# A routed attention kernel: its loop over sequences written out, one copy of the slot codes, and the calls of each engine in new orders

## The diff under test

The Fori loop of `body` becomes a Python loop, so 28 sequences are written out with constant semaphore values. The codes are copied once from PSUM (scaled by 32768) instead of twice; the one copy is transferred to both sides of `code_pair`, whose rows 32 and 96, set once at the start, hold 32768 and -32768. The last sequence's output products are placed between its last transposes (`project_last`). Each engine's list of calls is in a new order; for instance `scores(b, 7, 2)` moves from the next sequence's list to the end of its own. The calls themselves are the same ones.

```diff
-            with eng.Fori(0, (B - 4) // 2) as i:
+            for i in range((B - 4) // 2):
                 steps(i * 2 + 1, 1, True, True)
                 steps(i * 2 + 2, 0, True, True)
...
-                    sp.wait_ge(code_made, 2 * b + 2)
+                    sp.wait_ge(code_made, b + 1)
+                both = lambda t: t.rearrange("p (o j) -> p o j", o=1).broadcast_to([ND, 2, 2 * N])
...
-                    sp.dma_start(code_pair[64 * h:64 * h + ND, r], code[ND * head:ND * head + ND, par]).then_inc(code_in[r], 16)
+                    sp.dma_start(code_pair[64 * h:64 * h + ND, r], both(code[ND * head:ND * head + ND, par])).then_inc(code_in[r], 16)
...
-                fn(code[:, par, 0, :], p_misc[0:64, :], ACT.Copy, scale=-1.0, bias=1.0).then_inc(code_made, 1)
-                fn(code[:, par, 1, :], p_misc[0:64, :], ACT.Copy, scale=-BIG).then_inc(code_made, 1)
+                fn(code[:, par], p_misc[0:64, :], ACT.Copy, scale=CODE).then_inc(code_made, 1)
...
                 nc.gpsimd.memset(code_pair[:, :, :, :], 0.0).then_inc(zeroed, 1)
+                for n, (row, side, value) in enumerate(((32, 0, CODE), (96, 0, CODE), (32, 1, -CODE), (96, 1, -CODE))):
+                    pool.wait_ge(zeroed, n + 1)
+                    nc.gpsimd.memset(code_pair[row:row + 1, :, side, :], value).then_inc(zeroed, 1)
+                pool.wait_ge(zeroed, 5)
...
+            def project_last(b, par, lo, hi):
+
+                if lo == 0:
+                    pe.wait_ge(out_read, b)
+                    pe.wait_ge(relu_made, HC * b + HC)
+                if hi > HC:
+                    pe.wait_ge(yT_made, HP * b + hi - HC)
+                for n in range(lo, hi):
+                    features, weights = (hT[:, n, :], w2_out[:, n, :]) if n < HC else (yT[:, par, n - HC, :], wo_sb[:, n - HC, :])
+                    last = mm(p_misc[:, 0:256], weights, features, start=(n == 0), stop=(n == HC + HP - 1))
+                if hi == HC + HP:
+                    last.then_inc(out_mm, 1)
...
             def steps(b, par, more, more2):
                 if not first(b):
                     mix_values(b - 1, 4, 1 - par, 10)
-                    scores(b - 1, 7, 2)
                     transpose_probs(b - 1, 10, 5)
...
                 scores(b, 7, 1)
                 if more:
                     project_k(b + 1, 1, 1 - par)
+                scores(b, 7, 2)
...
                 transpose_probs(b - 1, 14, 7)
+                project_last(b - 1, 1 - par, 9, 12)
                 transpose_probs(b - 1, 15, 7)
+                project_last(b - 1, 1 - par, 12, 15)
                 mix_values(b - 1, 7, 1 - par, 16)
+                project_last(b - 1, 1 - par, 15, 16)
...
-            for part in range(3):
-                project_out(B - 1, (B - 1) % 2, part, False)
             transpose_out(B - 1)
```

More of the change, by code:

```diff
@@ L16 @@
 BIG = 1.0e9
+CODE = 32768.0
 EPS = 1.0e-5
@@ L117, in routed_attention_block @@
         posT = sb("posT", [PARTS * 2 * NH, N], bf16)
-        code = sb("code", [64, 2, 2, 2 * N], bf16)
+        code = sb("code", [64, 2, 2 * N], bf16)
         code_pair = sb("code_pair", [128, 4, 2, 2 * N], bf16)
@@ L291, in prologue @@
                 sp.dma_start(x_out[:, 0], x_tok[:, 0:1]).then_inc(x_out_in[0], 16)
-                sp.wait_ge(zeroed, 1)
+                sp.wait_ge(zeroed, 5)
                 replicate(0, 0, 0)
@@ L299, in steps @@
             def steps(b, par, more, more2):
+                place(b, 3, par)
+                place(b, 2, par)
+                replicate(b, 3, par)
+                place(b, 4, par)
+                place(b, 5, par)
+                replicate(b, 4, par)
+                replicate(b, 5, par)
+                place(b, 7, par)
                 if more2:
                     load_ln(b + 2, par)
[L302 to L307, removed]
                 replicate(b, 6, par)
-                place(b, 5, par)
+                place(b, 6, par)
                 replicate(b, 7, par)
                 if more:
+                    replicate(b + 1, 0, 1 - par)
+                    replicate(b + 1, 1, 1 - par)
                     place(b + 1, 0, 1 - par)
[L313 to L316, removed]
                     place(b + 1, 1, 1 - par)
-                    replicate(b + 1, 1, 1 - par)
                     replicate(b + 1, 2, 1 - par)
@@ L382, in transpose_positions @@
                 pe.wait_ge(pos_made, nb + 1)
-                pe.wait_ge(code_made, 2 * nb + 2)
+                pe.wait_ge(code_made, nb + 1)
                 for part in range(PARTS):
@@ L527, in steps @@
                     transpose_probs(b - 1, 12, 6)
+                if more:
+                    positions(b + 1, 1 - par)
                 scores(b, 0, 1)
@@ L532, in steps @@
                 scores(b, 0, 2)
-                if more:
-                    positions(b + 1, 1 - par)
                 scores(b, 1, 0)
+                project_q(b, 3, par)
+                scores(b, 1, 1)
                 if not first(b):
                     transpose_probs(b - 1, 14, 7)
-                project_q(b, 3, par)
-                scores(b, 1, 1)
                 scores(b, 1, 2)
@@ L551, in steps @@
                 scores(b, 2, 1)
-                project_q(b, 4, par)
                 if more:
@@ L555, in steps @@
                 transpose_probs(b, 0, 0)
+                project_q(b, 4, par)
                 scores(b, 2, 2)
-                project_q(b, 5, par)
+                scores(b, 3, 0)
                 transpose_probs(b, 1, 0)
-                scores(b, 3, 0)
                 if more:
                     turn(b + 1, 1)
+                project_q(b, 5, par)
                 mix_values(b, 0, par, 2)
                 scores(b, 3, 1)
-                transpose_probs(b, 2, 1)
                 if more:
                     turn(b + 1, 2)
+                transpose_probs(b, 2, 1)
                 scores(b, 3, 2)
@@ L580, in steps @@
                 transpose_probs(b, 5, 2)
+                project_q(b, 7, par)
+                mix_values(b, 2, par, 6)
                 if not first(b):
                     project_out(b - 1, 1 - par, 0, more)
-                mix_values(b, 2, par, 6)
-                project_q(b, 7, par)
                 transpose_probs(b, 6, 3)
                 scores(b, 5, 0)
-                scores(b, 5, 1)
                 if not first(b):
                     project_out(b - 1, 1 - par, 1, more)
+                    project_out(b - 1, 1 - par, 2, more)
                 transpose_probs(b, 7, 3)
+                scores(b, 5, 1)
                 scores(b, 5, 2)
@@ L593, in steps @@
                     project_k(b + 1, 0, 1 - par)
-                if not first(b):
-                    project_out(b - 1, 1 - par, 2, more)
                 mix_values(b, 3, par, 8)
@@ L598, in steps @@
                     project_q(b + 1, 0, 1 - par)
-                scores(b, 6, 0)
                 if not first(b):
                     transpose_out(b - 1)
+                transpose_probs(b, 8, 4)
+                scores(b, 6, 0)
                 scores(b, 6, 1)
-                transpose_probs(b, 8, 4)
                 if more2:
@@ L607, in steps @@
                 transpose_probs(b, 9, 4)
[L608 to L611, removed]
                 if more2:
@@ L614, in steps @@
                 if more:
+                    project_q(b + 1, 1, 1 - par)
+                scores(b, 7, 0)
+                scores(b, 7, 1)
+                if more:
                     project_k(b + 1, 1, 1 - par)
+                scores(b, 7, 2)
             def finish(b, par):
                 mix_values(b - 1, 4, 1 - par, 10)
-                scores(b - 1, 7, 2)
                 transpose_probs(b - 1, 10, 5)
+                project_last(b - 1, 1 - par, 0, 2)
                 transpose_probs(b - 1, 11, 5)
+                project_last(b - 1, 1 - par, 2, 5)
                 mix_values(b - 1, 5, 1 - par, 12)
                 transpose_probs(b - 1, 12, 6)
+                project_last(b - 1, 1 - par, 5, 7)
                 transpose_probs(b - 1, 13, 6)
+                project_last(b - 1, 1 - par, 7, 9)
                 mix_values(b - 1, 6, 1 - par, 14)
                 transpose_probs(b - 1, 14, 7)
+                project_last(b - 1, 1 - par, 9, 12)
                 transpose_probs(b - 1, 15, 7)
+                project_last(b - 1, 1 - par, 12, 15)
                 mix_values(b - 1, 7, 1 - par, 16)
+                project_last(b - 1, 1 - par, 15, 16)
             body(pe, steps, prologue)
             finish(B, 0)
-            for part in range(3):
-                project_out(B - 1, (B - 1) % 2, part, False)
             transpose_out(B - 1)
@@ L771, in steps @@
             def steps(b, par, more, more2):
+                if not first(b):
+                    exps(b - 1, 14, 0)
                 keep_later(b, 0, 0)
@@ L778, in steps @@
                     exps(b - 1, 14, 1)
+                    keep_yT(b - 1, 6, 1 - par)
                     exps(b - 1, 15, 0)
```

(155 more changed lines are left out.)

## The computation

```python
# x: 32 sequences x 256 tokens x 128; 16 heads of 64, 4 key/value heads, 4 nodes, top 2
xn = layernorm(x)
q, k, v = xn @ wq, xn @ wk, xn @ wv                 # k, v repeated for 4 heads each
tk_vals, tk_idx = top_k(xn @ wr, 2)                 # per token and head, among 4 nodes
tk_w = softmax(tk_vals)
member = one_hot(tk_idx, 4).sum(-2) > 0
pos = cumsum(member, axis=tokens) - member          # a token's place within its node
for n in range(4):
    c, s = cos(pos[..., n]), sin(pos[..., n])
    qr, kr = q * c + rotate_half(q) * s, k * c + rotate_half(k) * s
    scores = where(causal & member[key, n], qr @ kr.T * D ** -0.5, -1e9)
    outs.append(softmax(scores) @ v)
y = (tk_w[..., None] * take(outs, tk_idx)).sum(nodes) @ wo
h = relu((xn @ Win + bin_)[..., None] * W1 + b1)    # 64 units, 16 inner features each
ffn = (einsum(h, W2) + b2) @ Wout + bout
out = x + y + ffn
```

## The kernel as it stood

| | |
|---|---|
| time, median of three runs | 2527.05 us (2525.53 to 2529.64) |
| time of the profiled execution | 2528.39 us |
| its span | 2526.6 us |
| instructions | 66590 |
| TensorE busy | 2301.6 us (91%) |
| VectorE busy | 2022.2 us (80%) |
| ScalarE busy | 2242.8 us (89%) |
| GpSimd busy | 1748.9 us (69%) |
| idle of TensorE in the first 60.00 us | 38.8 us (21.19 us busy) |
| idle of TensorE in the last 46.60 us (from 2480.00 us) | 13.5 us (33.12 us busy) |
| chain that ended last | PE 48%, ACT 18%, issue 14%, DVE 14% |
| DMA packets of instructions | 402, 4.69 MB |

### Profiler output for the unedited kernel

How to read it: one execution, slowest core, us unless ns; L and a number is a source line. 1 busy time by engine, 2 the same in 40 slices (tenths; PEclk the granted TensorE clock), 3 DMA queues, 4 the chain that set the end, 5 groups by cost and what they waited for, 6 DMA issues and landing times.

```text
span 2526.6 us, 66590 instructions
## 1 busy us (share of the span) xinstructions
PE 2301.6 (91%) x17506; PEld 1452.8 (57%) x17506; DVE 2022.2 (80%) x5459; ACT 2242.8 (89%) x6757; POOL 1748.9 (69%) x1803
## 2 busy tenths in 40 slices
PE   3899899998989999899998999989899998999997
PEld 2565565565656555566555565556566555666555
DVE  6789787888878888788887877978788887888974
ACT  3899899898989989899898998989899898999995
POOL 3777677776667767677676776767677676777773
PEclk9999999999999999999999999999999999999998
DMA  5222222222222222222232322222222223232220
GB/s 141 66 53 68 60 68 68 61 57 63 68 65 63 62 60 60 68 68 64 50 72 60 71 60 60 62 64 64 68 68 54 68 60 69 63 68 57 66 65 14
DMA packets 85298, 161.98 MB, mean 64 GB/s; under 512 B 21440, under 2 KB 47936, under 8 KB 84896
## 3 DMA queue, kind: packets, MB, share of 16 engines
q1 hardware_dynamic: 84896, 157.30, 27.0%
HBM read 14.61 MB, written 4.19 MB: 7 GB/s over the span
## 4 chain that ended last, share of the span: by engine, by line
PE 48%; ACT 18%; issue 14%; DVE 14%; POOL 1%; DVEq 1%; ACTq 1%; POOLq 0%
PE p_sum L440 10%; PE p_alt L440 9%; PE p_pt L468 5%; PE p_pt L457 5%; PE p_misc L483 3%; DVE merged L1030 3%; PE p_qk L408 3%; ACT cs L697 2%; DVE probs L1067 2%; PE p_qk L409 2%; ACT hT L703 2%; DVE prod_q L1019 2%; PE p_sum L448 2%; ACT later L710 2%; DVE neg_max L1038 2%
## 5 line engine op out<-in xcount | busy, mean ns | idle before, releaser
L1374 POOL TENSOR_SCALAR scaled<-exp,recip,wslot 128x128 f32<-128x128 f32 (+1 forms) x1024 | 504.7, 502 | 681.1 <-DVE recip L1046 681.1
L1356 POOL TENSOR_TENSOR prod_k<-k_sb,pair_cs 128x1024 f32<-128x1024 f32 x256 | 605.3, 2365 | 19.6 <-ACT k_sb L739 19.3
L1038 DVE TENSOR_REDUCE neg_max<-merged 128x4 f32<-128x1024 f32 (+1 forms) x512 | 474.1, 942 | 2.2
L440 PE MATMUL p_sum<-rot 64*128 64x256 f32 (+1 forms) x2048 | 426.1, 495 | 0.0
L440 PE MATMUL p_alt<-rot 64*128 64x512 f32 (+1 forms) x2048 | 417.2, 486 | 0.0
L1365 POOL TENSOR_TENSOR rot<-prod_q 128x512 f32<-128x512 f32 x256 | 325.9, 1273 | 25.9 <-DVE prod_q L1019 20.2
L1019 DVE TENSOR_TENSOR prod_q<-p_qk,pair_cs 128x1024 f32<-128x1024 f32 x256 | 311.3, 1216 | 36.9 <-PE p_qk L409 33.7
L1365 POOL TENSOR_TENSOR rot<-prod_k 128x512 f32<-128x512 f32 x256 | 325.7, 1272 | 18.7
L468 PE MATMUL p_pt<-probsT,v_sb 128*64 128x256 f32 (+1 forms) x2048 | 228.4, 345 | 118.8 <-ACT probsT L734 90.9
L457 PE MATMUL p_pt<-cst,probs 128*128 128x128 f32 x1536 | 271.0, 286 | 42.1 <-DVE probs L1067 28.4
L734 ACT ACTIVATE probsT<-p_pt 128x384 f32<-128x384 f32 x512 | 246.9, 482 | 68.4 <-PE p_pt L457 67.5
(11 more groups left out here) (155 smaller groups left out, 5015.7 us busy)
## 6 DMA issues: line engine op xcount, KB each, us to landing
pair_cs<-cs SPq DMA_DIRECT2D x1024, 128.0 KB, 2.3
code_pair<-code SPq DMA_DIRECT2D x512, 8.0 KB
x_ln<-in_L_attn_x_dram SPq DMA_DIRECT2D x32, 128.0 KB, 2.2
x_out<-in_L_attn_x_dram SPq DMA_DIRECT2D x32, 128.0 KB, 2.1
out_dram<-x_out SPq DMA_DIRECT2D x32, 128.0 KB, 2.2
wq_sb<-in_L_attn_wq_dram SPq DMA_DIRECT2D x1, 512.0 KB, 3.6
wo_sb<-in_L_attn_wo_dram SPq DMA_DIRECT2D x1, 512.0 KB, 4.4
cst<-shape_constants SPq DMA_DIRECT2D x1, 384.0 KB, 3.5
```

The source lines that it names most:

```text
L440: mm(to, q, key, start=(factor is code_pair), stop=False)
L1038: nc.vector.tensor_reduce(neg_max[:, m, to], merged[:, m, cols].rearrange("p (a j) -> p a j", a=4), AX.X, ALU.max, negate=True).then_inc(m ...
L1356: tt(prod_k[:, :, :].rearrange("p c (s i) -> p c s i", s=2), k_sb[:, kv % 2].rearrange("p c (o i) -> p c o i", o=1).broadcast_to([128, 2, ...
L1374: ts(scaled[:, r, cols], exp0[:, r, cols], recip0[:, r, n:n + 1], wslot[:, par, n, g, 0:1], ALU.mult, ALU.mult).then_inc(scaled_made, 1)
```

## Expected

The prediction took the kernel to be bound by a ring through four engines, the last-ending chain passing between TensorE and ScalarE in every sequence. Its sum was 2527 - 60 - 10 - 16 - 3 = 2438 us, range 2402 to 2474.

## Timing with the edit

New time over old: 0.9758, so faster.

| | before | after |
|---|---|---|
| time, median | 2526.88 us (2525.53 to 2529.64) | 2466.03 us (2465.35 to 2466.54) |
| span of the profiled execution | 2526.6 us | 2463.6 us |
| instructions | 66590 | 58936 |
| PE / DVE / ACT / POOL busy | 2301.6 / 2022.2 / 2242.8 / 1748.9 us | 2255.4 / 2013.6 / 2226.0 / 1758.1 us |
| instruction packets | 402, 4.69 MB | 317, 3.77 MB |

The ratio is 0.9758 (95% interval 0.9741 to 0.9775): 61 us faster. Forecast were 2438 us and a range of 2402 to 2474.

What follows compares the result with a forecast made beforehand.

Steps and rivals of the forecast that it cites:

- register arithmetic: In the loop, counted together with the new orders: acts on waits between full engines, 0.5 us per sequence, 16 us off.
- a turn of the loop: At the jump back of the Fori loop: writing it out removes jump and refill, 13 x 4.6 = 60 us off.
- Straight code is supplied without stops: Instruction supply of the written-out loop: the loop is likely already streamed each round, so straight code need not stall more.
- A ScalarE instruction of 0.58 us less in each sequence: One copy of the codes on ScalarE: takes out 18.5 us in all, of which 10 us were counted.
- so most of what a wait or an instruction of either costs in a sequence shows up in the time: For TensorE and ScalarE, on the ring: their waits and instructions mostly count in the time, but none fully.
- The new orders bring a little: Engines' lists of calls, counted with the register arithmetic: 0.5 us per sequence, 16 us off; TensorE has about 4 us free.
- strongest way to the other side: New orders put VectorE and ScalarE waits wrongly, 2.5 us in each of 32 sequences, ending at 2545 us; slower: chance 0.03.
- The spread last products take 3 us from the tail: At the kernel's end: spreading the last products behind the last transposes takes about 3 us off.
- floor: Whole kernel: TensorE's busy time plus idle start and end, about 2301.6 + 39 + 13 = 2354 us.

## Looking back

### Why the prediction was right on the direction and on the loop, and wrong on its other three terms

The main cause of the 61 us gain is the loop written out. Written out and nothing else, the kernel took 2452.5 us instead of 2527.94, 75.4 us less. The rest of the change gives back 14.

| step | time without and with it | difference | forecast |
|---|---|---|---|
| loop written out alone | 2527.94 to 2452.5 us | -75.4 us | -60 (register arithmetic apart) |
| one copy of the codes | 2452.5 to 2455.2 us | +2.7 us | -10 |
| last products spread | 2455.2 to 2444.97 us | -10.2 us | -3 |
| all lists in the new orders | 2444.97 to 2466.03 us | +21.1 us | -16 (with register arithmetic) |

The third difference is between kernels timed at different times, beside which the kernel before took 2527.94 and 2526.04 us, so it is good to about 2 us.

- **The forecast said that a turn of the loop costs the sequence that holds it 4.6 us: right.** In the trace of before, the 13 sequences with a turn are 65.3 us longer than at 74.5 us each, 5.0 a turn. After its branch back TensorE idles 2.1 us and VectorE, which comes to its own branch some 9 us later, 2.8 us, each with no next instruction to run. The chain that ended last goes through both stops in every turn (2.1 and 3.2 us on average). The forecast named only TensorE's 2.08 us on that chain and took its 4.6 us from one turn; others cost up to 6.8. The two dearest (6.5 and 6.8) are those behind which TensorE's granted clock was at 0.50, the level of 1.2 GHz, for twice 3.4 us and not once. With 7 rounds of four sequences the kernel took 2491.19 us, 37 us less for 7 turns less, 5.2 a turn.
- **Straight code is supplied without stops: right.** Written out, all sequences in the middle of the kernel take 74.1 us, and no stop on the chain that ended last is longer than 0.8 us.
- **The register arithmetic was counted in one lump with the orders, 0.5 us a sequence.** Sequences of the loop without a turn took 74.5 us, and those behind the loop, and all in the middle of the written-out kernel, 74.1. That is some 11 us over 28 sequences, and part of the 75.4. That it is the arithmetic is not shown: with rounds of four, whose sequences all have it, every fourth took 74.2 us.
- **A ScalarE instruction of 0.58 us less in each sequence was to count for half: wrong in sign.** The step that failed is "so most of what a wait or an instruction of either costs in a sequence shows up in the time". With one copy ScalarE was busy 69.23 us of a sequence instead of 69.82, and the sequence stayed at 74.1. An engine that is 94% busy still had room at that place of its list. The cost was at the start: four fills of one row each on GpSimd, 7.37 us in all, made two small VectorE instructions on the way to the first normalization take 1.54 and 1.82 us instead of 0.17.
- **The new orders bring a little: wrong, and the term furthest off.** They cost 21.1 us: 74.7 us a sequence instead of 74.1 (0.6 x 31 = 19). In one sequence TensorE is busy 70.00 us instead of 70.55 and ScalarE 69.33 instead of 69.82, and both are idle longer. Which wait makes a sequence longer stays open. VectorE's waits for ScalarE's copy of the later scores went from 23.6 us in the written-out kernel with the old orders to 149.8, but its waits for ScalarE's second exponentials fell from 211.4 to 75.4, and all its waits for ScalarE together are the same, 303.3 and 302.5 us. The forecast's strongest way to the other side was that the new orders put waits in the wrong place, at 2.5 us a sequence; the loss came in at 0.6, and that VectorE and ScalarE bear it is not shown. (Its own sum, 2527 - 60 + 80, is 2547 us and not 2545.) VectorE's list alone is not at fault: put back among the other new lists it gave 2513.04 us.
- **With the loop kept, new orders, codes and tail together gave 2571.63 us, 44 us slower than before.** Turns cost 7.5 us each there instead of 5.0. ScalarE stopped at them as well, but what varies with their cost is the clock: where the granted clock stayed at 1.00, a turn cost 5.0 to 5.4 us, and where its mean over the sequence fell to 0.92, 14.3. Nobody had forecast this.
- **The spread last products take 3 us from the tail: right in sign, a third of the size.** They brought 10.2 us. The forecast gave no working for its 3 us. Of the 32 matmuls of these products 24 leave the end of the chain; six take 1.30 us at full clock, so by estimate that alone is 5.2 us. Much of the rest is the clock: left in one piece, the products follow 8.3 us in which TensorE is busy 5.00 us and its granted clock is 0.50, the lower level of 1.2 GHz. They run at a mean of 0.77 and take 8.83 us, where 32 at full clock would take about 6.9. Spread, they fill those waits, and the granted clock is 1.00 (2.4 GHz) over the 17 us that hold them.

The sum, 2438 us, was 28 us too low. The two terms that gave less than forecast (codes 13 us, orders 37 us) outweighed the two that gave more (15 and 7 us), which leaves 28. That the time came out within the range owes something to luck, since 50 us of error one way met 22 the other. The forecast's floor, 2354 us, took TensorE's busy time as fixed; it fell from 2301.6 to 2255.4 us with the same 17506 matmuls.

### What to carry to other kernels

A turn of a hardware loop is priced per engine from the gap between its branch and its next instruction, and per sequence by comparing one that holds a turn with one that doesn't; fewer, longer rounds buy their share of what writing out buys, here half the turns for half of the 75 us. Where two engines reach their branches at different times, the stops of both can lie on the chain, and the granted clock of the time behind a turn belongs to its price. Where four engines are each 73 to 95% busy in a ring, an instruction spared is worth nothing until the steady period shows it, and an order of calls is worth only what the whole set of lists measures together. One wait that grows says little while another shrinks: it is their sum that has to be compared. Last, small work put into the waits of a drained tail keeps TensorE's clock up for what comes after it.

### What the runs showed of the hardware that was not expected

- In the kernel before, the same taken branch costs the issuing of VectorE and TensorE 3.1 to 3.8 us and that of ScalarE and GpSimd 0.27 to 0.31 us. With the calls in other orders ScalarE's costs 2.40 to 2.73 us, and with rounds of four sequences, whose body of GpSimd is twice as long, GpSimd's costs 1.11 to 1.13 us.
- Behind each turn of the kernel before TensorE's granted clock was at 0.50 for 3.4 us, behind two of them twice. The whole time at 0.50 in the trace was 78.5 us, and 20.8 us in the kernel that is only written out, 17.1 us of each in the tail.
- Filling one row of 2048 bf16 elements takes GpSimd 1.80 us (7.37 us for four), the whole tile of 128 rows of 4096 elements 3.51 us: the rows beside it come free.
- Two small tensor_scalar instructions of VectorE, 0.17 us alone, took 1.54 and 1.82 us while GpSimd filled rows, each until a fill ended; scalar_tensor_tensor and tensor_tensor in the same stretch stayed at 0.16 and 0.17 us.
